# Merging two Mamba branches: one branch read into SBUF a stage earlier, half-partition loads on two queues, four input tiles

**Profiler page.** One profiled execution on the slowest core, in us unless ns is written; L12 is line 12 of the kernel. 1 busy time (PEld: TensorE's weight loads), 2 busy tenths in 40 slices (PEclk: granted clock), 3 DMA queues, 4 the chain that ended last, 5 costly groups with the idle time before them and its releaser, 6 DMA issues. The chain is left out here.

```text
span 7435.4 us, 119549 instructions
## 1 busy us (share of the span) xinstructions
PE 6438.8 (87%) x36560; PEld 3391.8 (46%) x36560; DVE 5528.0 (74%) x5048; ACT 3983.0 (54%) x6942; POOL 3926.6 (53%) x2716
## 2 busy tenths in 40 slices
PE   8968699999987369776999999999899999999970
PEld 7852233333355124565222222222267777777750
DVE  4653577777722268211999999999989999999975
ACT  4425466666621457201767677676555555555532
POOL 0100122222200300000999999999889999999960
PEclk9989799999988689856999999999989999999985
DMA  2253233334345623434222222222100000000026
GB/s 71 71 168 133 64 99 100 100 96 100 100 127 120 262 82 102 132 91 65 39 41 38 41 37 41 38 40 39 26 16 10 10 10 9 10 9 10 9 43 191
DMA packets 638162, 518.33 MB, mean 70 GB/s; under 512 B 249981, under 2 KB 569251, under 8 KB 629563
## 3 DMA queue, kind: packets, MB, share of 16 engines
q1 hardware_dynamic: 637947, 515.62, 28.3%
HBM read 304.91 MB, written 171.32 MB: 64 GB/s over the span
## 5 line engine op out<-in xcount | busy, mean ns | idle before, releaser
L2311 POOL TENSOR_TENSOR spa_hc<-spa_hs,spa_cr 128x966 f32<-128x966 f32 x592 | 1314.1, 2240 | 41.6 <-DVE spa_hs L2605 38.7
L2605 DVE TENSOR_TENSOR_SCAN spa_hs<-spa_p_d,spa_hs,spa_bx 128x967 f32<-128x967 f32 x584 | 1304.3, 2233 | 0.7 <-ACT spa_p_d L2504 0.7
L2749 POOL TENSOR_TENSOR spe_hc<-spe_hs,spe_bcu 128x1024 f32<-128x1024 f32 x520 | 1219.7, 2362 | 65.5 <-DVE spe_hs L2961 64.7
L2961 DVE TENSOR_TENSOR_SCAN spe_hs<-spe_p_d,spe_bx 128x1024 f32<-128x1024 f32 x520 | 1161.1, 2274 | 36.4 <-ACT spe_p_d L2909 33.0
L2836 PEld LDWEIGHTS spe_p_y<-spe_idt,spe_hc 128*128 128x128 f32 x8320 | 966.4, 192 | 143.5 <-issue 143.5
L1065 DVE TENSOR_REDUCE attention_nm<-attention_p_s 128x2 f32<-128x640 f32 x1024 | 788.6, 811 | 261.3 <-PE attention_p_s L922 260.1
L2836 PE MATMUL spe_p_y<-spe_idt,spe_hc 128*128 128x128 f32 x8320 | 979.7, 276 | 0.0
L1023 ACT ACTIVATE attention_pr<-attention_p_t 128x512 f32<-128x512 f32 x1280 | 710.7, 599 | 426.0 <-PE attention_p_t L945 289.7
L2504 ACT ACTIVATE spa_p_d<-spa_p_d,spa_av 128x483 f32<-128x483 f32 x1184 | 704.0, 634 | 376.5 <-PE spa_p_d L2375 376.5
L2909 ACT ACTIVATE spe_p_d<-spe_p_d 128x896 f32<-128x896 f32 x520 | 445.5, 900 | 760.2 <-PE spe_p_d L2819 759.9
L2375 PE MATMUL spa_p_d<-spa_du,spa_hot 32*128 32x483 f32 x2368 | 644.4, 619 | 12.6 <-DVE spa_hs L2605 3.2
(11 more groups left out here) (427 smaller groups left out, 10621.6 us busy)
## 6 DMA issues: line engine op xcount, KB each, us to landing
attention_qs<-scratch_qp SPq DMA_DIRECT2D x768, 64.0 KB, 2.8
spa_uc<-spa_du SPq DMA_DIRECT2D x148, 241.5 KB
attention_rc<-scratch_den SPq DMA_DIRECT2D x128, 256.0 KB
scratch_qp<-patch_parts SPq DMA_DIRECT2D x64, 384.0 KB, 2.3
spa_xt<-scratch_x SPq DMA_DIRECT2D x148, 121.5 KB, 2.7
front_xs<-in_x_dram SPq DMA_DIRECT2D x64, 256.0 KB, 2.9
scratch_xf<-front_out SPq DMA_DIRECT2D x128, 128.0 KB, 2.5
patch_x<-scratch_xf SPq DMA_DIRECT2D x8, 2048.0 KB, 18.7
```

The source lines that it names most:

```text
L2311: nc.gpsimd.tensor_tensor(hc[:, k % 8:k % 8 + 2, :], hs[:, k:k + 2, 0:NA], cr2[:, s % 2, :].unsqueeze(1).broadcast_to([128, 2, NA]), ALU.m ...
L2605: last = nc.vector.tensor_tensor_scan(joined(hs, j), p_d[j % 2][:, 511 - NA:512 + NA], joined(bx, j), hs[:, k, NA - 1:NA], ALU.mult, ALU.add)
L2749: nc.gpsimd.tensor_tensor(hc[:, k, :, d, :].rearrange("p s d t -> p d s t"), hs[:, k % 2, d, :, :], rows, ALU.mult)\
L2961: nc.vector.tensor_tensor_scan(hs[:, k % 2, d].rearrange("p d s t -> p (d s t)"), p_d[h][:, :], bx[:, k % 2, d].rearrange("p d s t -> p (d ...
```

**Old kernel.**

| what | value |
| --- | --- |
| time, median of 3 runs | 7425.35 us (7419.53 to 7432.88) |
| the profiled execution's own time | 7437.15 us |
| its span | 7435.4 us |
| busy over the span: PE, DVE, ACT, POOL | 6438.8, 5528.0, 3983.0, 3926.6 us |
| granted TensorE clock, mean | 0.925 |
| chain of waits that ended last, the largest shares | DMA into the first branch's tile (`merge_v`) 1%, DMA into the input tile (`merge_xs`) 1% |

**Task.**

```python
# x2: input of the last layer (4, 64, 128, 128); only 65 columns of each row come out non-constant
# in the two Mamba results, the rest of the columns is zero there
ys = mamba_fwd(tokens_of_pixels(x2), ...)        # pixel (spatial) mamba
ye = mamba_fwd(tokens_of_channels(x2), ...)      # channel (spectral) mamba
a  = silu(group_norm(ys, spa_gn_w, spa_gn_b, 4))
b  = silu(group_norm(ye, spe_gn_w, spe_gn_b, 4))
w  = softmax(att_w)                              # two weights
out = a * w[0] + b * w[1] + x2-dependent residual terms
```

**Patch.**

`ys` is read into an SBUF tensor `v_spa` that is allocated around the last two stages; SyncE issues its four transfers in the channel mamba, after the weights and the first four input tiles, and that stage waits for them at its end. In the merge, `ye` is read in quarters, the lower half of the partitions by SyncE's queue and the upper half by ScalarE's. VectorE takes the statistics in four rounds, 10 `bn_stats` of `v_spa` and then 10 of the arrived quarter of `ye`. The input has four tile buffers; its loads are split over the same two queues, the first four are issued ahead of the statistics, and later ones one tile at a time. The constant columns are filled only for the first two tiles of each `a`. All loops of the merge are unrolled.

```diff
+def by_batch(t):
+    return t.rearrange("c (a p n) -> a p c n", a=2, p=2)
 # in spectral_mamba, SyncE, after the weights and the first input tiles:
+            for a in range(2):
+                for p in range(2):
+                    sp.dma_start(v_spa[64 * p:64 * p + 64, a, :], by_batch(ys)[a, p]).then_inc(spa_in, 16)
             stream(sp, NC, UE, HEAD, 4, (0, next_load), (3, store))
...
+            sp.wait_ge(spa_in, 64)
 # in merge_branches:
-        v = [st.sb(f"v{q}", [128, 2, K]) for q in range(2)]
-        xs = st.sb("xs", [128, 2, N])
+        v = [v_spa, st.sb("v", [128, 2, K])]
+        xs = st.sb("xs", [128, UX, N])
...
+        def load_ye(eng, p):
+            for i in range(4):
+                a, h = i // 2, i % 2
+                n = slice(h * K // 2, (h + 1) * K // 2)
+                eng.dma_start(v[1][64 * p:64 * p + 64, a, n], by_batch(ye)[a, p][:, n]).then_inc(v_in[i], 16)
+        def load_x(eng, p, k):
+            a, n, u = k // (2 * NS), k % (2 * NS), k % UX
+            if k >= UX:
+                eng.wait_ge(x_scaled[u], k // UX)
+            eng.dma_start(xs[64 * p:64 * p + 64, u, :], by_batch(x2)[a, p][:, n * N:(n + 1) * N]).then_inc(x_in[u], 16)
 # SyncE
-            for q, src in enumerate((ys, ye)):
-                for a in range(2):
-                    for p in range(2):
-                        sp.dma_start(v[q][64 * p:64 * p + 64, a, :], src[:, (2 * a + p) * K:(2 * a + p + 1) * K]).then_inc(v_in[2 * q + a], 16)
-            for a in range(2):
-                @turns(sp, NS)
-                def _(j):
-                    for s in range(2):
-                        sp.wait_ge(x_scaled[s], a * NS + j)
-                        for p in range(2):
-                            sp.dma_start(xs[64 * p:64 * p + 64, s, :], x2[:, bass.ds((2 * j + s) * N + (2 * a + p) * K, N)])\
-                                .then_inc(x_in[s], 16)
-                    for s in range(2):
-                        sp.wait_ge(merged[s], a * NS + j + 1)
-                        sp.wait_ge(filled[s], a * NS + j + 1)
-                        sp.dma_start(ov[:, a, bass.ds((2 * j + s) * NR, NR), :], os[:, s]).then_inc(stored[s], 16)
+            load_ye(sp, 0)
+            for k in range(UX):
+                load_x(sp, 0, k)
+            for i in range(4 * NS):
+                a, n, s = i // (2 * NS), i % (2 * NS), i % 2
+                if UX <= i + UX - 1 < 4 * NS:
+                    load_x(sp, 0, i + UX - 1)
+                sp.wait_ge(merged[s], i // 2 + 1)
+                sp.wait_ge(filled, 2 * a + s + 1)
+                sp.dma_start(ov[:, a, n * NR:(n + 1) * NR, :], os[:, s]).then_inc(stored[s], 16)
 # ScalarE
+            load_ye(act, 1)
+            for k in range(UX):
+                load_x(act, 1, k)
             act.wait_ge(max_ready, 1)
...
+            for i in range(4 * NS):
+                a, n, s = i // (2 * NS), i % (2 * NS), i % 2
+                if i >= 2:
+                    act.wait_ge(merged[s], i // 2)
+                if UX <= i + UX - 1 < 4 * NS:
+                    load_x(act, 1, i + UX - 1)
+                for q, t in enumerate((t1, t2)):
+                    nc.scalar.activation(t[:, s, :], v[q][:, a, n * N:(n + 1) * N], ACT.Silu, ...)
+                if n < 2:
+                    if a:
+                        act.wait_ge(stored[s], 16 * NS)
+                    nc.scalar.activation(os[:, s, :, L:W - LR], ...).then_inc(filled, 1)
 # VectorE
-            for i in range(4):
-                dve.wait_ge(v_in[i], 32)
-                @turns(dve, K // BN)
-                def _(j):
-                    nc.vector.bn_stats(...)
+            half = K // BN // 2
+            for i in range(4):
+                for q in range(2):
+                    if q:
+                        dve.wait_ge(v_in[i], 32)
+                    for n in range(half * (i % 2), half * (i % 2) + half):
+                        nc.vector.bn_stats(bs[:, 2 * q + i // 2, n, :], v[q][:, i // 2, n * BN:(n + 1) * BN]).then_inc(counted, 1)
...
+            for i in range(4 * NS):
+                a, n, s, u = i // (2 * NS), i % (2 * NS), i % 2, i % UX
+                dve.wait_ge(x_in[u], 32 * (i // UX) + 32)
+                if i:
+                    dve.wait_ge(merged[1 - s], (i + 1) // 2)
+                nc.vector.tensor_scalar(tx[:, :], xs[:, u, :], at[:, 6:7], None, ALU.mult).then_inc(x_scaled[u], 1)
+                # the three operations that follow are those of before, with the same waits
```

More of the change, by code:

```diff
@@ L2630, with spectral_mamba @@
 LF = B * H * FULL
-def spectral_mamba(nc, x2, w_in, w_conv, w_xd, w_dt, w_bc, dt_b, skip_d, a_wide, a_mask, w_out, ident, ye):
+def by_batch(t):
+    return t.rearrange("c (a p n) -> a p c n", a=2, p=2)
+def spectral_mamba(nc, x2, w_in, w_conv, w_xd, w_dt, w_bc, dt_b, skip_d, a_wide, a_mask, w_out, ident, ye, ys, v_spa):
     NC, UE, HEAD = LF // GP, 4, 9
@@ L2678, in spectral_mamba @@
             st.sem(n) for n in ("bc_done", "cu_copied", "bx_ready", "bx_pool", "summed", "y_ready", "out_done", "out_copied"))
+        spa_in = st.sem("spa_in")
         dta_done, decayed, scanned, weighted = st.sem2("dta_done"), st.sem2("decayed"), st.sem2("scanned"), st.sem2("weighted")
@@ L2978, with merge_branches @@
 BN = 416
-def merge_branches(nc, ys, ye, x2, gmat, gwb, att, out):
+def merge_branches(nc, v_spa, ye, x2, gmat, gwb, att, out):
     K = H * FULL
-    NS = H // NR // 2
+    NS, UX = H // NR // 2, 4
     N = NR * FULL
@@ L3013, in merge_branches @@
         v_in = [st.sem(f"v_in{i}") for i in range(4)]
-        x_in, filled, silu_ready, x_scaled, added, merged, stored = (st.sem2(n) for n in (
-            "x_in", "filled", "silu_ready", "x_scaled", "added", "merged", "stored"))
+        x_in, x_scaled = [st.sem(f"x_in{u}") for u in range(UX)], [st.sem(f"x_scaled{u}") for u in range(UX)]
+        filled = st.sem("filled")
+        silu_ready, added, merged, stored = (st.sem2(n) for n in ("silu_ready", "added", "merged", "stored"))
         ov = out.rearrange("(a p) c h w -> (p c) a h w", a=2)
         block = st.block()
+        def load_ye(eng, p):
[8 more added lines that the diff above has]
+            eng.dma_start(xs[64 * p:64 * p + 64, u, :], by_batch(x2)[a, p][:, n * N:(n + 1) * N]).then_inc(x_in[u], 16)
         @block.sync
@@ L3051, in _ @@
             act.wait_ge(const_ready, 1)
-            for a in range(2):
-                @turns(act, NS)
-                def _(j):
[L3055 to L3064, removed]
+            for i in range(4 * NS):
[5 more added lines that the diff above has]
+                for q, t in enumerate((t1, t2)):
+                    nc.scalar.activation(t[:, s, :], v[q][:, a, n * N:(n + 1) * N], ACT.Silu,
+                                         scale=sh[:, 0, q, a:a + 1], bias=sh[:, 1, q, a:a + 1]).then_inc(silu_ready[s], 1)
+                if n < 2:
+                    if a:
+                        act.wait_ge(stored[s], 16 * NS)
+                    nc.scalar.activation(os[:, s, :, L:W - LR], zv[:, a:a + 1].unsqueeze(2).broadcast_to([128, NR, W - LR - L]),
+                                         ACT.Copy).then_inc(filled, 1)
         @block.tensor
@@ L3091, in _ @@
             link(nc.vector.tensor_scalar(at[:, 6:7], at[:, 6:7], 1.0, None, ALU.add))
+            half = K // BN // 2
             for i in range(4):
-                dve.wait_ge(v_in[i], 32)
-                @turns(dve, K // BN)
-                def _(j):
-                    nc.vector.bn_stats(bs[:, i, bass.ds(j, 1), :].rearrange("p m s -> p (m s)"), v[i // 2][:, i % 2, bass.ds(j * BN, BN)])\
-                        .then_inc(counted, 1)
+                for q in range(2):
[3 more added lines that the diff above has]
+                        nc.vector.bn_stats(bs[:, 2 * q + i // 2, n, :], v[q][:, i // 2, n * BN:(n + 1) * BN]).then_inc(counted, 1)
             dve.wait_ge(counted, 4 * (K // BN))
@@ L3123, in _ @@
             nc.vector.scalar_tensor_tensor(zv[:, :], zs[:, 1, :], at[:, 4:5], zv[:, :], ALU.mult, ALU.add).then_inc(const_ready, 1)
[L3124 to L3142, removed]
@@ new lines, in _ @@
+            for i in range(4 * NS):
[4 more added lines that the diff above has]
+                nc.vector.tensor_scalar(tx[:, :], xs[:, u, :], at[:, 6:7], None, ALU.mult).then_inc(x_scaled[u], 1)
+                dve.wait_ge(silu_ready[s], 2 * (i // 2) + 2)
+                dve.wait_ge(x_scaled[u], i // UX + 1)
+                nc.vector.scalar_tensor_tensor(tx[:, :], t1[:, s, :], at[:, 3:4], tx[:, :], ALU.mult, ALU.add).then_inc(added[s], 1)
+                dve.wait_ge(added[s], i // 2 + 1)
+                if i >= 2:
+                    dve.wait_ge(stored[s], 16 * (i // 2))
+                tv = tx[:, :].rearrange("p (r w) -> p r w", w=FULL)
+                sv = t2[:, s, :].rearrange("p (r w) -> p r w", w=FULL)
+                nc.vector.scalar_tensor_tensor(os[:, s, :, 0:L], sv[:, :, 0:L], at[:, 4:5], tv[:, :, 0:L], ALU.mult, ALU.add)
```

(8 more changed lines are left out.)

**Predicted.** VectorE was taken to bound the first part about as much as the load, and DMA traffic the tile loop; 44 and 38 us saved, 82 off 7425, gave 7343 us, between 7322 and 7363.

**Effect.** Change in run time: -1.0%.

The changed kernel takes 7345.65 us (median; 7338.2 to 7355.87), beside 7422.44 us for the kernel before in the same comparison: a ratio of 0.990, 95% interval 0.9888 to 0.9912, or 77 us less.

The account below looks back on a forecast made before the run.

Parts of the forecast that it names:

- nothing would be lost in the channel mamba: Channel mamba: the first branch's read, some 41 us of DMA behind the first input tiles, was expected to cost nothing.
- The slow case: The read holds up the channel mamba 41 us, merge traffic stays at 207 GB/s: about 7442 us, chance of slower 0.02.
- The first part: Merge, branch load and statistics: half the branch bytes leave, so 48 us instead of 92, 44 saved.
- ScalarE's issue time ahead of its exponential: Merge's first part: ScalarE's eight transfers issued ahead of its first exponential, counted within the 48 us.
- The tile loop: Merge, 16 tiles: input comes three tiles ahead and beside the stores, so 74 us instead of 112, 38 saved.
- the rate: Tile loop: stores and remaining input take 80 us at 290 GB/s, 66 at 350 or so; VectorE's floor is 57.
- Two queues: Merge's first part: the load left needs 41 us at 207 GB/s, less if the two queues go faster.

**Why the prediction was right in its sum and wrong in two of its terms.**

**The outcome and its cause.** The prediction was 7343 us, 82 less than before; measured were 7346 us, 77 less. Two things made it, both in the merge, which went from 220.7 to 142.2 us. First, the read of one branch left the merge: with it put back the merge's first part (from its first transfer to its first SiLU) took 95.4 us instead of 69.1, with 28.5 us of VectorE waiting for the branches. That is 26 of the 34 us which this part gained; the other 8 came with what else is new there (two queues, reading by quarters, the order of the statistics), which was not tried apart. Second, the input tiles come early: with two tiles loaded by pairs on one queue, as before, the tile loop and its end took 118.4 us instead of 73.1, with 50.9 us of VectorE waiting for input tiles. The dropped fills and the unrolled loops did nothing that can be seen, since that run had both and its loop was as long as before the change (117.3 us). The larger share, 44 of 78 us, is the tile loop's.

**That nothing would be lost in the channel mamba: right.** From its first transfer to its last operation on VectorE it took 1817.2 us before, 1817.6 with the moved read and 1816.0 with the read taken out again. An input tile queued behind the read landed after 36.9 us instead of 3.4 at most, and that was hidden. The slow case, in which this read held up the channel mamba, didn't come about.

**The first part, 92 us of statistics and waits down to 48: the term was mis-sized, 44 saved where it was 34.** The statistics with their waits in fact fell further than forecast, from 42.3 + 49.3 = 91.6 us to 40.4 + 2.0 = 42.4 us. But VectorE came to them only 19.9 us after the first issue instead of 4.4: 49 gained, 15.5 given back. The step that failed is that only ScalarE's issue time ahead of its exponential was counted, and not what its loads do to the transfers beside them. Its queue moved 3.39 MB and kept the DMA engines 91.8% busy in the 17 us in which SyncE's queue got 0.34 MB through, and VectorE doesn't begin before three parameter transfers of 67 KB on that queue. It waits for them first because its program does: its statistics of the branch that is already in SBUF read none of the three, so taking them first is a way out that was not tried. With ScalarE's loads held until the parameters had landed, these took 3.2 us and the first part fell to 62.3 us, not all the way, as ScalarE's eight issues then cost 5.1 us ahead of its exponential, the one cost of them that the prediction had counted. With every transfer on SyncE's queue neither cost is there, and the first part took 56.2 us.

**The tile loop, 112 us of VectorE's busy and idle time down to 74: mis-sized the other way, 38 saved where it was 44.** VectorE's busy time stayed at 57.2 us as forecast, with 10.5 us idle, so 67.7. The step that failed is the rate: the prediction took the DMA engines as the bound at 290 to 350 GB/s, read from slices of the old loop, in which loads and stores alternated (three of those slices already stood at 378). In the new loop loads and stores run together, at 384 and 373 GB/s in two windows of 20 us in which the engines are full. At 384 GB/s the loop's 23.19 MB would take 60 us (an estimate), so the DMA engines come down to about VectorE's 57.2 us and no longer stand above it. Neither bounds the loop alone: VectorE's tiles took 61.0 us from the first to the last where its own pace, 3.74 us a tile, gives 56.

**Two queues: a gain in rate, and more lost than gained.** The prediction left open that the branch load could be faster on two queues. It went from 207 GB/s to at most 241, and to 236 where the two halves ran side by side. But with the second branch on one queue (213 GB/s) the first part was 9.2 us shorter, not longer. In the tile loop one queue for all took 75.0 us beside 73.1. The Trainium skill, "DMA: Bandwidth & Descriptors", section "Issuing engines are not separate DMA queues", says that transfers started by several engines run on the same 16 DMA engines, and that starting them on several saves only the time of issue. These runs agree that the engines are shared; they differ in that a second queue also raised the rate somewhat, and cost the small transfers of the first one 15 us.

The two errors, 10 us too much and 6 us too little, partly cancelled. That the total came so close is luck in part, and no proof of its terms.

**What to carry to other kernels.**

Read an input that is ready early during a stage that leaves the DMA engines idle (in the channel mamba before the change SyncE's queue took 10.4% of the engines' time from 5393 to 5443 us, about where the read went), and keep several tiles of input on their way so that no load waits for a store: the two waits that this removed were 49 and 50 us in all, and each showed in VectorE's idle time with the tile's name beside it. When a second queue is added, look at what small transfer on the first one the stage's first instruction needs, and let it land before the bulk starts. Price a change of this size inside the stage, from its first transfer to its end in each trace, as the two profiles differed by 21 us already in the stages that were the same.

**What was not expected of the hardware.**

Three small transfers on one queue had landed only 17 us after the last of them was issued, while another queue streamed rows of 16.6 KB, though all three were issued within 1.3 us of that queue's first transfer; before the change, with the branch loads issued behind them on the same queue, each took at most 1.8 us.

The branch loads stayed at 207 to 245 GB/s with full DMA engines (share 0.98 to 1.02), while the tile loop moved 384 in a window of 20 us. The Trainium skill, "SBUF — State Buffer", section "Door 1: The DMA port swizzle", says that 64 partitions reach only 8 of SBUF's 16 ports, and gives 196 GB/s for a transfer of 1 MiB; the halves read one after the other ran at 207 GB/s (2 MB a transfer) and 213 (1 MB), 6 and 9% above that figure. The two halves side by side got no further than 236 GB/s with the second branch alone and 245 with both branches. The 16 engines were full either way, with one half after the other (share 0.99) and with both at once (1.01 and 1.02), so a second queue found no idle engine; what sets the rate of a full engine here was not tried and stays open.
